# Weighing attention scores through the transposed one-hot, in a graph attention kernel with segment sums

**Profile.** The page is one execution under the profiler, slowest core; times in us unless marked ns, Lnnn a source line. Parts: engine busy times, 40 slices in busy tenths (PEclk is TensorE's granted clock), DMA queues, the critical chain, the costliest instruction groups (busy, mean ns, idle before and its releaser), DMA issues. The chain is left out here.

```text
span 6323.7 us, 119798 instructions
## 1 busy us (share of the span) xinstructions
PE 5456.1 (86%) x25067; PEld 4061.0 (64%) x25068; DVE 4648.9 (74%) x11797; ACT 3218.6 (51%) x12137; POOL 3959.0 (63%) x3580
## 2 busy tenths in 40 slices
PE   3689988988988888898698898998898988889889
PEld 3456655655655556565477777777777777777777
DVE  8687865555544444322599999999999999999995
ACT  4223223232322323222377777777777777777774
POOL 2466666666656656656666666666666666666661
PEclk9799999999999999999899999999999999999999
DMA  8433344334334424323699999998988888898835
GB/s 298 151 108 115 130 141 138 105 136 145 110 122 139 141 100 137 134 96 127 235 333 303 305 303 303 306 300 301 304 298 300 296 299 301 301 305 301 301 107 170
DMA packets 488176, 1350.47 MB, mean 214 GB/s; under 512 B 89614, under 2 KB 167222, under 8 KB 484858
## 3 DMA queue, kind: packets, MB, share of 16 engines
q0 software_dynamic: 230240, 900.22, 41.9%
q1 hardware_dynamic: 206904, 371.04, 18.1%
q10 hardware_dynamic: 50850, 77.03, 3.4%
HBM read 1074.68 MB, written 350.21 MB: 225 GB/s over the span
## 5 line engine op out<-in xcount | busy, mean ns | idle before, releaser
L941 POOL DMA_INDIRECT ukvx<-kvx_table,udst x1856 | 2113.3, 1139 | 1000.6 <-issue 468.5
L325 POOL DMA_INDIRECT records<-rows,slot_i x1660 | 1759.9, 1060 | 1126.4 <-DVE rows L572 510.1
L650 PE MATMUL w_ps<-w2s,hid 128*128 128x256 f32 x6656 | 1645.4, 402 | 246.6 <-DVE rows L572 226.0
L650 PEld LDWEIGHTS w_ps<-w2s,hid 128*128 128x128 f32 x6656 | 1295.1, 200 | 619.5 <-DVE rows L572 265.3
L756 ACT ACTIVATE hid<-hid_ps,b1t 128x512 f32<-128x512 f32 x832 | 525.6, 683 | 1889.7 <-PE hid_ps L639 966.1
L572 DVE TENSOR_TENSOR rows<-w_ps,b2b 128x512 f32<-128x512 f32 x832 | 569.1, 686 | 1201.1 <-PE w_ps L650 539.3
L1042 PE MATMUL uq_ps<-aggr,uonehotT 128*128 (+1 forms) x3712 | 1035.1, 401 | 324.8 <-issue 179.2
L1060 PE MATMUL ag_ps<-ukvx,uonehot 128*128 128x256 f32 x3712 | 955.1, 380 | 3.7 <-ACT uonehot L977 3.3
L1056 PE MATMUL ag_ps<-ukvx,uonehot_cut 128*128 128x256 f32 x3712 | 957.7, 381 | 0.5 <-issue 0.5
L1042 PEld LDWEIGHTS uq_ps<-aggr,uonehotT 128*128 128x128 f32 x3712 | 632.2, 190 | 472.1 <-issue 418.9
L1060 PEld LDWEIGHTS ag_ps<-ukvx,uonehot 128*128 128x128 f32 x3712 | 706.2, 190 | 102.5 <-issue 3.9
(11 more groups left out here) (162 smaller groups left out, 5220.1 us busy)
## 6 DMA issues: line engine op xcount, KB each, us to landing
urec<-records SPq DMA_DIRECT2D x928, 260.0 KB
rbf_in<-in_edge_attr SPq DMA_DIRECT2D x207, 256.0 KB
kvx_table<-kvx ACTq DMA_DIRECT2D x10, 3456.0 KB
ukvx<-kvx_table,udst POOLq DMA_INDIRECT x1856
records<-rows,slot_i POOLq DMA_INDIRECT x1661
records<-kvx SPq DMA_DIRECT2D x1, 25480.0 KB
fbase<-x_plus_h SPq DMA_DIRECT2D x14, 896.0 KB, 7.1
out<-fout SPq DMA_DIRECT2D x13, 896.0 KB, 4.9
```

The source lines that it names most:

```text
L325: pool.indirect_dma_start(recs, bass.IndirectOffsetOnAxis(ap=slot_i[:, q, t:t + 1], axis=0), rows[:, q, t, :], None).then_inc(scattered[q] ...
L650: m = pe.matmul(w_ps[j % 2][:, h, :], hid[:, k % 2, c, h, j * P:(j + 1) * P], w2s[:, c, :], start=(h == 0 and c == 0), stop=(c == 1), skip ...
L941: pool.indirect_dma_start(kvx[:, k, j, :], None, table, bass.IndirectOffsetOnAxis(ap=dst_i[:, k, j:j + 1], axis=0), bounds_check=NPAD - 1, ...
```

**Starting point.**

- median of 3 runs: 6325.07 us
- profiled execution: 6325.8 us, span 6323.7 us
- TensorE matmul, busy over the span: 5456.1 us, 86%
- VectorE: 4648.9 us, 74%
- ScalarE: 3218.6 us, 51%
- GpSimd: 3959.0 us, 63%
- gathers in the edge stage: 1856, mean 1139 ns
- scores scaled (L1127), per operation: 175 ns
- transposes (L1034), per operation: 219 ns

**Task.**

```python
# N = 12500 nodes, E = 212500 edges sorted by row, H = 256, NH = 8 heads of HD = 32
h = relu(layernorm(x))
xn = layernorm(h) * ln_w + ln_b
w_phys = (silu(rbf @ w1 + b1) @ w2 + b2) * cutoff[:, None]
msg_phys = xn[col] * w_phys
Q = (xn @ wq + bq).reshape(n, NH, HD)          # K, V alike
q_e, k_e, v_e = (Q[row], K[col], V[col])
scores = jnp.sum(q_e * k_e, axis=-1) / np.sqrt(HD)
scores = scores * cutoff[:, None]
attn = jax.nn.softmax(scores, axis=1)          # over the 8 heads of an edge
msg_attn = (attn[..., None] * v_e).reshape(-1, H)
aggr = jax.ops.segment_sum(msg_phys + gate * msg_attn, row, num_segments=n)
return x + h + aggr @ wo + bo
```

**Change tried.** The transposed one-hot is now made from `ohc`, which carries the cutoff, in float32, so that the gathered queries come out times the cutoff; the root of the head's size is multiplied into the query weights and bias once, in the first stage. VectorE's operation that scaled the scores is gone. ScalarE makes `ohc` three units ahead, in place of two, and TensorE's transposes wait for it. All engines' steady loop runs over 16 units, and the registers are loaded once in 16 units (21 on TensorE, 16 on ScalarE, and there later in the unit than before).

```diff
@@ first stage, ScalarE
+            act.activation(wqs[:], wqs[:], ACT.Copy, scale=float(HD) ** -0.5).then_inc(s["gated"], 1)
+            act.activation(bq_b[:], bq_b[:], ACT.Copy, scale=float(HD) ** -0.5).then_inc(s["gated"], 1)
...
-        turn_ps = [ps(f"turn_ps{k}", [P, 4, P], BF16) for k in range(2)]
+        turn_ps = [ps(f"turn_ps{k}", [P, 4, P]) for k in range(2)]
...
-        GATHER_AHEAD, SELECT_AHEAD, TURN_AHEAD = 5, 4, 2
+        GATHER_AHEAD, SELECT_AHEAD, CUT_AHEAD, TURN_AHEAD = 5, 4, 3, 2
...
@@ turns
-            with eng.Fori(begin, TURNS - 1) as i:
+            if (TURNS - 1 - begin) % 2:
                 for k in range(DEPTH):
-                    body(i * DEPTH + k, k, i, False, False)
+                    body(begin * DEPTH + k, k, begin, False, False)
+                begin += 1
+            with eng.Fori(0, (TURNS - 1 - begin) // 2) as i:
+                for half in range(2):
+                    for k in range(DEPTH):
+                        body(i * (2 * DEPTH) + (begin + half) * DEPTH + k, k, i * 2 + (begin + half), False, False, half, False)
...
@@ edge stage, SyncE, before it loads a record
                     sp.wait_ge(s["phys_done"], u - (DEPTH - 1))
-                    sp.wait_ge(s["weighted"], u - (DEPTH - 1))
                     sp.wait_ge(s["cut_ready"], u - (DEPTH - 1))
...
@@ edge stage, ScalarE
-            def unit(u, k, i, first, last):
-                if k == 0:
-                    _, bucket_of[:] = nc.values_load_multi_w_load_instructions(
-                        unit_bucket[0:1, 1:DEPTH + 1] if first else unit_bucket[0:1, bass.ds(u + 1, DEPTH)],
...
+            def unit(u, k, i, first, last, half=0, single=True):
                 ahead(evacuate, TURN_AHEAD, u, k, i, first, last)
-                ahead(cut_off, TURN_AHEAD, u, k, i, first, last)
+                ahead(cut_off, CUT_AHEAD, u, k, i, first, last)
                 ahead(destinations, GATHER_AHEAD, u, k, i, first, last)
                 behind(share, 2, u, k, i, first)
                 exponent(u, k, i, first)
+                if k == 0 and half == 0:
+                    n = DEPTH if single else 2 * DEPTH
+                    _, bucket_of[0:n] = nc.values_load_multi_w_load_instructions(
+                        unit_bucket[0:1, 1:n + 1] if first else unit_bucket[0:1, bass.ds(u + 1, n)],
...
@@ edge stage, TensorE
             def turn(u, k, i, first):
-                pe.wait_ge(s["onehot_ready"], u + 1)
+                pe.wait_ge(s["cut_ready"], u + 1)
...
-                    m = pe.transpose(turn_ps[k % 2][:, j, :], ohb[:, k, j, :], ident_bf[:])
+                    m = pe.transpose(turn_ps[k % 2][:, j, :], ohc[:, k, j, :], ident[:])
...
@@ aggregate
-                pe.wait_ge(s["cut_ready"], u + 1)
                 pe.wait_ge(s["phys_done"], u + 1)
...
@@ TensorE, unit
-                if k == 0:
-                    _, near[:] = nc.values_load_multi_w_load_instructions(
-                        unit_bucket[0:1, 0:DEPTH + LAG + 2] if first else unit_bucket[0:1, bass.ds(u, DEPTH + LAG + 2)],
+                if k == 0 and half == 0:
+                    n = (DEPTH if single else 2 * DEPTH) + LAG + 2
+                    _, near[0:n] = nc.values_load_multi_w_load_instructions(
+                        unit_bucket[0:1, 0:n] if first else unit_bucket[0:1, bass.ds(u, n)],
...
@@ edge stage, VectorE
-            def weigh(u, k, i, first):
-                q = k % 2
-                dve.wait_ge(s["scored"], u + 1)
-                dve.scalar_tensor_tensor(sc[:, q], sc[:, q], float(HD) ** -0.5, rec[:, k, :, R_CUT:R_CUT + 1].to_broadcast([P, 2, NH]), ALU.mult, ALU.mult).then_inc(s["weighted"], 1)
-
             def maximum(u, k, i, first):
                 q = k % 2
-                dve.wait_ge(s["weighted"], u + 1)
+                dve.wait_ge(s["scored"], u + 1)
...
@@ VectorE, select
-                    dve.wait_ge(s["turned"], u - (DEPTH - 1))
...
                 behind(invert, 1, u, k, i, first)
-                weigh(u, k, i, first)
                 maximum(u, k, i, first)
```

More of the change, by code:

```diff
@@ L656, in node_turn @@
                 if t == 0:
-                    pe.wait_ge(s["gated"], 2)
+                    pe.wait_ge(s["gated"], 4)
                     pe.wait_ge(s["xn_done"], i)
@@ L855, in edges @@
         ohb = sb("uonehot_bf", [P, DEPTH, 2, P], BF16)
-        ident_bf = sb("uident_bf", [P, P], BF16)
         oh = sb("uonehot", [P, DEPTH, 2, P])
@@ L870, in edges @@
             "zeroed", "narrow", "blank", "dst_ready", "dst_waited", "onehot_ready", "cut_ready", "turned", "ohT_ready", "qe_done",
-            "qk_done", "phys_done", "scored", "weighted", "max_done", "exp_ready", "recip_done", "share_ready",
+            "qk_done", "phys_done", "scored", "max_done", "exp_ready", "recip_done", "share_ready",
             "av_done", "ag_waited", "ag_done", "kept", "q_waited")}
@@ L998, in _, with unit @@
                 destinations(k, k, 0, True)
-            bucket_of = [None] * DEPTH
+            bucket_of = [None] * (2 * DEPTH)
+            for k in range(CUT_AHEAD):
+                cut_off(k, k, 0, True)
             for k in range(TURN_AHEAD):
                 evacuate(k, k, 0, True)
-                cut_off(k, k, 0, True)
-            def unit(u, k, i, first, last):
-                if k == 0:
-                    _, bucket_of[:] = nc.values_load_multi_w_load_instructions(
-                        unit_bucket[0:1, 1:DEPTH + 1] if first else unit_bucket[0:1, bass.ds(u + 1, DEPTH)],
-                        engines=[mybir.EngineType.Activation], min_val=0, max_val=BUCKETS - 1,
-                        skip_runtime_bounds_check_because="the table was clamped to the last bucket where it was written")
+            def unit(u, k, i, first, last, half=0, single=True):
                 ahead(evacuate, TURN_AHEAD, u, k, i, first, last)
-                ahead(cut_off, TURN_AHEAD, u, k, i, first, last)
+                ahead(cut_off, CUT_AHEAD, u, k, i, first, last)
                 ahead(destinations, GATHER_AHEAD, u, k, i, first, last)
@@ L1014, in unit @@
                 exponent(u, k, i, first)
+                if k == 0 and half == 0:
+                    n = DEPTH if single else 2 * DEPTH
+                    _, bucket_of[0:n] = nc.values_load_multi_w_load_instructions(
+                        unit_bucket[0:1, 1:n + 1] if first else unit_bucket[0:1, bass.ds(u + 1, n)],
+                        engines=[mybir.EngineType.Activation], min_val=0, max_val=BUCKETS - 1,
+                        skip_runtime_bounds_check_because="the table was clamped to the last bucket where it was written")
                 if not (first and k < LAG):
-                    keep(u - LAG, bucket_of[k])
+                    keep(u - LAG, bucket_of[half * DEPTH + k])
             turns(act, unit)
@@ L1066, in _, with unit @@
             query(0, 0, 0, True)
-            near = [None] * (DEPTH + LAG + 2)
-            def unit(u, k, i, first, last):
+            near = [None] * (2 * DEPTH + LAG + 2)
+            def unit(u, k, i, first, last, half=0, single=True):
                 ahead(turn, TURN_AHEAD, u, k, i, first, last)
-                if k == 0:
-                    _, near[:] = nc.values_load_multi_w_load_instructions(
-                        unit_bucket[0:1, 0:DEPTH + LAG + 2] if first else unit_bucket[0:1, bass.ds(u, DEPTH + LAG + 2)],
+                if k == 0 and half == 0:
+                    n = (DEPTH if single else 2 * DEPTH) + LAG + 2
+                    _, near[0:n] = nc.values_load_multi_w_load_instructions(
+                        unit_bucket[0:1, 0:n] if first else unit_bucket[0:1, bass.ds(u, n)],
                         engines=[mybir.EngineType.PE], min_val=0, max_val=BUCKETS - 1,
@@ L1075, in unit @@
                 if not (last and k + 1 >= DEPTH):
-                    query(u + 1, (k + 1) % DEPTH, near[k + LAG + 2], first and k + 1 < DEPTH)
+                    query(u + 1, (k + 1) % DEPTH, near[half * DEPTH + k + LAG + 2], first and k + 1 < DEPTH)
                 if not (first and k < LAG):
-                    aggregate(u - LAG, (k - LAG) % DEPTH, None if first and k == LAG else near[k], near[k + 1], first)
+                    aggregate(u - LAG, (k - LAG) % DEPTH, None if first and k == LAG else near[half * DEPTH + k], near[half * DEPTH + k + 1], first)
             def asked(i, k):
@@ L1122, in score, with maximum @@
                 dve.tensor_reduce(sc[:, q], kvx[:, k, :, 0:H].rearrange("p j (h d) -> p j h d", h=NH), AX_X, ALU.add).then_inc(s["scored"], 1)
-            def weigh(u, k, i, first):
+            def maximum(u, k, i, first):
                 q = k % 2
                 dve.wait_ge(s["scored"], u + 1)
-                dve.scalar_tensor_tensor(sc[:, q], sc[:, q], float(HD) ** -0.5, rec[:, k, :, R_CUT:R_CUT + 1].to_broadcast([P, 2, NH]), ALU.mult, ALU.mult).then_inc(s["weighted"], 1)
-            def maximum(u, k, i, first):
-                q = k % 2
```

(6 more changed lines are left out.)

**Outcome.** The kernel needs nearly the same time, 0.31% more.

The kernel after takes 6345.3 us (median of 35 runs, 6318.8 to 6375.56), the kernel before 6322.76 us (35 runs, 6305.53 to 6342.59). The ratio is 1.0031, with a 95% interval of 1.002 to 1.0041: slower by 0.3%, where 6185 us had been forecast.

The account below looks back on a forecast made before the run. The bound was to pass from VectorE to TensorE: 2.98 us plus 0.15 us of reads is 3.13, plus 0.07 us of gather waits 3.20 us per unit. 928 x 0.15 = 139 us less gave 6185 us, range 6125 to 6275.

Parts of the forecast that it names:

- Taking 0.2 us per unit from VectorE saves time: Edge stage: without the operation weighing the scores (0.21 us), VectorE's floor falls from 3.13 to about 2.92 us per unit.
- The 0.22 us above VectorE's floor are register reads of TensorE, of which half would go, and a late gather: Edge stage: stalls per unit, from TensorE's 1.54 us register read per eight units and VectorE's 1.22 us wait for a gather.
- The limit passes to TensorE at 2.98 us plus 0.15 us of reads: Edge stage: TensorE replaces VectorE as limit; a 2.5 us register read every 16 units adds 0.15 us, giving 3.13 us.
- The float32 transposes cost 0.11 us a unit: TensorE, edge stage: the float32 pair holds it 0.22 us against 0.11 in bfloat16, raising its floor to 2.98 us.
- The transposes should not wait for the cut: Edge stage: ScalarE, 74% busy, has room and cuts one unit further ahead, so TensorE's transposes should not wait; no time reckoned.
- DMA is close to its limit: Edge-stage gathers: 3.13 us per unit needs about 323 GB/s, DMA has carried 326; 0.07 us of waits kept per unit.
- The strongest way to the other side: Edge stage: transposes, cut dependence and DMA limit cost TensorE 0.2 us per unit more; about 6365 us; slower by over 0.5%: 0.04.

Follow-up runs that it names:

- turns of 8: The kernel after with its steady loop over 8 units and register reads once in 8 units again, nothing left out: 6338.4 us, ratio 1.0015.

**Why the prediction was wrong.**

**The main cause.** The kernel after took 6345.3 us, the kernel before 6322.76 us, where 139 us less had been forecast. The gain stayed away because a unit of the edge stage waits for completions of TensorE (the semaphore updates that let the waiting engines go) that arrive long after the matmuls' recorded ends. While gathers stand back to back on GpSimd, they arrive late; GpSimd stops only when it has used up its free buffers, after 5.3 gathers in the mean; then many of the completions held back arrive at once (six within 0.5 us in one pause), and it starts again. GpSimd waits for them too: the gather after a pause starts 4.06 us after the recorded end of the sum that frees its buffer, with one gather per unit 0.95 us. In the kernel before every one of the 121 waits of VectorE over 0.3 us was for a query product that had ended 2.9 to 5.3 us before. With the second gather of each unit left out, the kernel before fell from 6325 to 6126 us and 3 of 2272 completions were late; in the kernel after the same edit gave 5963 us, so that the change is worth 164 us when completions are in time. With that half of the gathers in bunches of four, 28 to 35% of the completions were late again, and the kernel before took 6238 us; most of those 111 us can come from gathers that the bunches themselves sent late.

**Taking 0.2 us per unit from VectorE saves time.** Wrong as the kernel stands. With only that operation left out, and nothing else changed, the kernel took 6305.57 us, 0.5% less, where 928 x 0.2 = 185 us were to be had; VectorE's idle time per unit went from 0.19 to 0.37 us. A busy share of 93% had been taken for a bound. The unit took 3.35 us and VectorE needed 3.13; the 0.22 us between them were not a remainder to be halved and added to a new floor but waiting for late completions, and it grew to 0.42 us (3.34 against a floor of 2.92) when VectorE's work shrank.

**The 0.22 us above VectorE's floor are register reads of TensorE, of which half would go, and a late gather.** This step failed, and it is the one that misled. A stall of VectorE of 1.22 us was read as a gather's landing, because the row says "remote". The gathers of a unit had landed at least 3.1 us before their use in 99% of the units. The query product that VectorE needed had ended 5.1 us earlier by its record, and its completion came 0.02 us before VectorE started. The register reads are no such term either: the kernel after with reads once in 8 units again took 6338.4 us, no different from the kernel after within what the runs tell. With half the gathers, the stall at the head of a turn was ScalarE's read (1.72 us, 39 times in 1000 us), for which TensorE waited; after the change, which reads later in ScalarE's unit, reads cost at most 0.05 us a unit.

**The limit passes to TensorE at 2.98 us plus 0.15 us of reads.** So it does once half of the gathers are gone: the kernel after then runs at 2.979 us a unit with TensorE busy 99%, the kernel before at 3.149 us, near VectorE's floor of 3.13. But both terms were too high (2.93 us undisturbed, at most 0.05 us of reads). By the forecast's own 3.13 us the change would have gained next to nothing there; it gained 164 us, so that this is near the 139 us forecast by luck. With all gathers none of it is seen: 3.391 us against 3.351.

**The float32 transposes cost 0.11 us a unit.** The pair does hold TensorE 0.22 us instead of 0.11, but TensorE's undisturbed unit grew only from 2.87 to 2.93 us: with half the gathers, the query product behind the pair takes 0.87 us to the next start after the change, and took 0.92 before. With all gathers neither figure is seen: with bfloat16 transposes put back into the kernel after it took 6351.61 us, not 102 us less.

**The transposes should not wait for the cut.** They do. In the kernel after TensorE stood idle 253.4 us before its transposes, 188.2 us of it until ScalarE had made the cut one-hot. One such wait shows how: ScalarE stood 2.33 us before its copy of the transposes, made the cut only after that copy, and TensorE stood 1.01 us for it (start, duration, engine, line, operation, idle time before).

```profile
5004.07 0.38 ACT L969 ACTIVATE uonehotT<-turn_ps 128x256 f32<-128x256 f32 x1 [2.33 <-remote]
5004.35 0.68 ACT L976 ACTIVATE uonehot_cut<-uonehot_bf,urec 128x128 f32<-128x128 bf16 x2
5005.09 0.44 PE L1041 MATMUL turn_ps<-ident,uonehot_cut 128*128 128x128 f32 x2 [1.01 <-ACT uonehot_cut L976]
```

So the change let a late completion reach TensorE's next transposes too. With half the gathers the wait is nearly gone (TensorE's weight loads stood 9.3 us in 1000 for the cut).

**DMA is close to its limit.** It does not hold the stage where it is: the padding units at the end move 79 GB/s, not 301, and take 3.33 us each. Whether it would at 3.13 us a unit with all gathers, no run shows.

**The strongest way to the other side** was given as 6365 us, by TensorE losing 0.2 us a unit to the transposes and to the cut. The time did end on that side, at 6345 us. The float32 transposes are not the reason; the wait for the cut may be.

**What stays open.** Why it is 0.3% slower is not settled. The likeliest rival is the new wait of the transposes for the cut, which no run took away by itself: of the kernel after's 196 waits of VectorE over 0.3 us, 41 ended with a query product that had itself ended less than 0.1 us before, where the kernel before has none, and such waits make 0.06 us a unit, against 0.04 us by which the unit grew. The granted clock can be a part: it was at half for 71.7 us in 18 stretches of the kernel after, and VectorE came some 11 us behind its mean pace in them, where 0.04 us a unit make 30 us over the same 760 units. The longer gathers are not the reason: they take 1.156 us after and 1.142 before, but 1.139 us with bfloat16 transposes, where the unit took 3.393 us. Nor is the mechanism known by which a gather in line behind another holds completions back, or whether spreading all the gathers would free them: a run that tried to pace them left them in runs of 5.85, and took 6333 us.

**What to carry to other kernels.**

Before a busy engine is taken for the bound, its pace when nothing disturbs it has to be the pace of the stage; here 3.13 against 3.35 us said that it was not. A remainder is to be explained before it is added to a new floor. Find the instruction that a stalled engine really waits for, by its number, and compare when that one ended with when the stall ended. A stretch of the same trace in which one suspect is absent (padding units without traffic, here) can clear it without a run, and the work of an engine that is only 68% busy may have to be taken away to see whether it holds the others. A new dependence is to be followed back to what it waits for when the trace is at its worst, and not only when all is in time.

**What the runs showed of the hardware.**

TensorE's completions came up to 5 us after the recorded end of the matmul while six gathers stood back to back on GpSimd, and then six of them within 0.47 us; in the kernel before, completions of ScalarE were late in part as well (the exponential's: 18% by over 0.3 us), those of VectorE never. With one gather at a time in the kernel before, 3 of 2272 were late, although 72% of the query products' completions then fell within a gather's 1.0 us; those three came behind one of the 12 gathers that still followed another at once. It is the second one in line that goes with the delay. The Trainium skill ("SBUF — State Buffer", section "SBUF: two separate sides") has it that TensorE and ScalarE wait for nobody at the ports to SBUF, and that only VectorE and GpSimd share a pair. No run here shows a port, and whether the late completions have to do with one stays open.

The granted clock of TensorE stood at its upper level, 2.4 GHz, in most of the stage. Between units 100 and 860 it fell to 1.2 GHz for 3.4 to 6.8 us at a time: 2 stretches before and 18 after, 25 with turns of 8, and none with half the gathers. One of them, of the kernel after, with the stretches around it (start and end, length, then busy time and instructions of TensorE, its weight loads, VectorE, ScalarE and GpSimd, the granted share of the clock, DMA share, GB/s):

```profile
4516.00:4520.00 4.00, 2.18 (x11) 1.39 (x9) 4.00 (x11) 2.64 (x12) 2.12 (x3) 1.00 0.87 299
4520.00:4527.00 7.00, 6.39 (x17) 4.95 (x18) 4.74 (x14) 2.47 (x12) 3.30 (x3) 0.51 0.90 286
4527.00:4531.00 4.00, 4.00 (x22) 3.33 (x21) 3.27 (x9) 3.53 (x16) 2.83 (x3) 1.00 0.55 164
```

TensorE was busy 2.18 of the 4.00 us before its clock fell, and then needed 7 us for 17 matmuls, where it did 22 in the 4 us that followed.
